# A two-layer gated cross-attention kernel with an expert mixture: first loads reordered, small loads moved, expert sums retiled

**Profiler page.** One profiled execution on the slowest core, in us unless ns is written; L12 is line 12 of the kernel. 1 busy time (PEld: TensorE's weight loads), 2 busy tenths in 40 slices (PEclk: granted clock), 3 DMA queues, 4 the chain that ended last, 5 costly groups with the idle time before them and its releaser, 6 DMA issues.

```text
span 449.8 us, 7684 instructions; the slowest of 8 cores (441.5 to 449.8 us)
## 1 busy us (share of the span) xinstructions
PE 386.0 (86%) x3266; PEld 236.7 (53%) x3266; DVE 156.5 (35%) x293; ACT 153.5 (34%) x250; POOL 7.8 (2%) x30
## 2 busy tenths in 40 slices
PE   2969989996997898969899999968969768879695
PEld 2967658774665557736455455424534234324343
DVE  2534788673766982233221111110001001010012
ACT  3354765873865783433222121201000110101100
POOL 2000000001001000002000000000000000000000
PEclk9979999996999566998999999975675887585769
DMA  7699246387699409409799999999999999999993
GB/s 186 213 349 335 81 141 251 105 262 256 203 355 373 189 5 397 165 1 342 259 329 345 335 350 349 347 337 329 325 344 350 348 348 346 342 334 315 352 396 99
DMA packets 20475, 124.69 MB, mean 277 GB/s; under 512 B 3110, under 2 KB 4470, under 8 KB 5850
## 3 DMA queue, kind: packets, MB, share of 16 engines
q1 hardware_dynamic: 20442, 124.20, 79.5%
HBM read 123.99 MB, written 0.20 MB: 276 GB/s over the span
## 4 chain that ended last, share of the span: by engine, by line
DMA 36%; PE 16%; DVE 1%; ACT 0%; issue 0%; SPq 0%
DMA ring<-in_moe_gate 30%; DMA ring<-in_moe_down 6%; PE moe_fb L1217 6%; PE moe_gu L1194 6%; PE moe_ob L135 1%; PE moe_yb L1194 1%; PE moe_rb L1194 1%; SPq L1127 0%; PE moe_gu L1178 0%; PE moe_fb L1277 0%; PE moe_ob L1253 0%; DVE KT L1347 0%; PE moe_yb L1163 0%; PE moe_fb L1186 0%; ACT KT L1296 0%
## 5 line engine op out<-in xcount | busy, mean ns | idle before, releaser
L1194 PE MATMUL moe_gu<-ring,V 128*32 128x512 f32 x512 | 82.1, 721 | 12.2 <-DMA ring<-in_moe_gate 11.5
L1217 PEld LDWEIGHTS moe_fb<-both,KT 128*128 128x128 f32 x512 | 72.5, 226 | 33.5 <-issue 31.6
L1369 DVE COPY KT<-moe_gu 128x512 f32<-128x512 f32 x32 | 22.1, 692 | 193.0 <-PE moe_gu L1194 193.0
L1217 PE MATMUL moe_fb<-both,KT 128*128 128x24 f32 x512 | 75.6, 299 | 0.5 <-ACT KT L1302 0.5
L1302 ACT COPY KT<-moe_gu 128x512 f32<-128x512 f32 x32 | 18.6, 586 | 110.7 <-PE moe_gu L1194 110.7
L505 PE MATMUL trunk_big<-w,ctxT 128*128 128x512 f32 (+1 forms) x144 | 43.3, 452 | 0.0
L1194 PEld LDWEIGHTS moe_gu<-ring,V 128*32 128x32 f32 x512 | 12.6, 117 | 45.1 <-issue 41.3
L505 PEld LDWEIGHTS trunk_big<-w,ctxT 128*128 128x128 f32 (+1 forms) x144 | 28.7, 207 | 12.1 <-issue 5.1
L1194 PE MATMUL moe_yb<-ring,hT 128*32 128x512 f32 x128 | 22.0, 766 | 6.8 <-DMA ring<-in_moe_down 5.9
L1308 ACT ACTIVATE sg<-moe_fb 128x96 f32<-128x96 f32 x32 | 8.0, 250 | 58.2 <-PE moe_fb L1217 58.2
L260 ACT ACTIVATE work<-trunk_big 128x1200 f32<-128x1200 f32 x16 | 18.7, 1172 | 22.4 <-PE trunk_big L252 22.4
(11 more groups left out here) (207 smaller groups left out, 422.5 us busy)
## 6 DMA issues: line engine op xcount, KB each, us to landing
ring<-in_moe_gate SPq DMA_DIRECT2D x32, 1024.0 KB, 31.7
ring<-in_moe_up SPq DMA_DIRECT2D x32, 1024.0 KB, 32.1
ring<-in_moe_down SPq DMA_DIRECT2D x31, 1024.0 KB, 32.6
ring<-in_ffn SPq DMA_DIRECT2D x12, 1024.0 KB, 6.8
ring<-in_kv SPq DMA_DIRECT2D x3, 1024.0 KB, 17.9
ring<-in_wq SPq DMA_DIRECT2D x2, 1024.0 KB, 10.9
ring<-in_wo SPq DMA_DIRECT2D x2, 1024.0 KB, 12.4
ring<-in_ctx SPq DMA_DIRECT2D x4, 361.0 KB, 8.2
```

The lines of the kernel that those rows point to most:

```text
L1194: last = nc.tensor.matmul(bank[t * ST:(t + 1) * ST, :], operand(t), w[:, t * BANK:(t + 1) * BANK], start=start, stop=stop)
L1217: last = nc.tensor.matmul(fb[:, p % 2, at:at + CAP], parts[:, 2 * (p % 2) + k, t * P:(t + 1) * P], both[:], start=True, stop=True)
L1369: nc.vector.tensor_copy(parts[:, 2 * (p % 2) + 1, :], gu[:, (2 * p + 1) % 3, :]).then_inc(up_out, 1)
```

**Old kernel.**

| what | value |
| --- | --- |
| median of three runs | 453.79 us (453.08 to 454.64) |
| profiled execution's own time, and its slowest core's span | 451.77 us, 449.8 us (others 441.5 to 445.6) |
| TensorE busy | 386.0 us, 86% of the span |
| VectorE busy, ScalarE busy | 156.5 us, 153.5 us |
| moved by DMA | 124.69 MB, mean 277 GB/s |
| L1217 (sums and transposes, 128x24 each), 512 instructions | 75.6 us busy, 299 ns each |
| L1369 and L1302 (copies of up and gate products out of PSUM) | 692 ns on VectorE, 586 ns on ScalarE, 32 of each |
| granted TensorE clock of the core, mean | 0.851 |

**Reference program.**

```python
x = x + tanh(g_xattn[0]) * cross_attention(layernorm(x), ctx)      # 16 heads of 32: softmax(q @ k.T / sqrt(32)) @ v, four 512x512 weights
x = x + tanh(g_ffn[0])   * ternary_ffn(layernorm(x))               # weights rounded to -1, 0, 1 times a scale; inner width 2048
x = x + tanh(g_xattn[1]) * tempered_attention(layernorm(x), ctx)   # a small network sets each head's temperature from its scores
x = x + tanh(g_ffn[1])   * expert_choice(layernorm(x))             # 8 experts; each takes its 24 best rows:
    # h = silu(rows @ w_gate[e].T) * (rows @ w_up[e].T);  y = h @ w_down[e].T;  out[rows] += gating * y
```

**Modification.** The first quarters are issued in one run and `x` after them; the values' weights come before the query weights, the `cols` biases after the values' weights. Gates and the first output bias move to behind the sixth feed-forward piece, the small network's loads and the second output bias to behind six expert pieces. The gates' tanh moves later in ScalarE's program. In the expert stage, both products leave PSUM by VectorE's transposes of 32x32 blocks (the gate's copy was ScalarE's), and `turn` puts `both` (now 32 columns) on TensorE as the weights in four groups of 32 columns, each with 96 moving columns.

```diff
-PLAN = [("wq", 0, 3), ("w", 1, 4), ("f", 0, 5), ...
+PLAN = [("w", 1, 4), ("wq", 0, 3), ("f", 0, 5), ...
...
-                quarter("w", 0)
-                quarter("ctx", 0)
-                quarter("w", 1)
-                quarter("ctx", 1)
-                sp.dma_start(S.X[0:NQ, :], A["x"]).then_inc(x_in, 16)
-                for i in (2, 3):
+                for i in range(DC):
                     quarter("w", i)
                     quarter("ctx", i)
-                sp.dma_start(S.cols[:].rearrange("p l k c -> p (l k c)"), A["cols"]).then_inc(cols_in, 16)
-                sp.dma_start(S.gates[:, 0:2], A["g_xattn"].broadcast_to([P, 2])).then_inc(gates_in, 16)
-                sp.dma_start(S.gates[:, 2:4], A["g_ffn"].broadcast_to([P, 2])).then_inc(gates_in, 16)
+                sp.dma_start(S.X[0:NQ, :], A["x"]).then_inc(x_in, 16)
                 for kind, n, _ in PLAN:
                     load(kind, n)
+                    if (kind, n) == ("w", 1):
+                        sp.dma_start(S.cols[:].rearrange("p l k c -> p (l k c)"), A["cols"]).then_inc(cols_in, 16)
                     if (kind, n) == ("f", 3):
                         sp.dma_start(S.bias_rows[:], A["bv"].rearrange("l o (c p) -> (l o c) p", p=P)).then_inc(bias_v_in, 16)
-                for layer in range(2):
-                    sp.dma_start(S.bias_o[layer][:], A["bo"][layer].broadcast_to([P, D])).then_inc(bias_o_in, 16)
-                (the six loads of the small network, w1 to b3)
+                    if (kind, n) == ("f", 5):
+                        sp.dma_start(S.gates[:, 0:2], A["g_xattn"].broadcast_to([P, 2])).then_inc(gates_in, 16)
+                        sp.dma_start(S.gates[:, 2:4], A["g_ffn"].broadcast_to([P, 2])).then_inc(gates_in, 16)
+                        sp.dma_start(S.bias_o[0][:], A["bo"][0].broadcast_to([P, D])).then_inc(bias_o_in, 16)
...
                 expert_pieces(3, 6, own_slots=False)
+                (the six loads of the small network, w1 to b3)
+                sp.dma_start(S.bias_o[1][:], A["bo"][1].broadcast_to([P, D])).then_inc(bias_o_in, 16)
                 load("wo", 1)
                 expert_pieces(6, 8)
...
@@ ScalarE, trunk: after the first keys, and again after the values of layer 0
-                act.wait_ge(gates_in, 32)
-                nc.scalar.activation(S.tanh_g[:], S.gates[:], ACT.Tanh).then_inc(gates_done, 1)
...
                 values_out(V0 + 5)
+                act.wait_ge(gates_in, 32)
+                nc.scalar.activation(S.tanh_g[:], S.gates[:], ACT.Tanh).then_inc(gates_done, 1)
...
@@ VectorE, trunk
-                for i in range(3):
+                for i in range(DC):
                     queries_rest(i)
                 dve.wait_ge(x_in, 16)
                 norms[0].statistics(link)
-                queries_rest(3)
...
@@ expert stage, GpSimd: `both` is summed over 32 columns of each group (it was 24)
@@ expert stage, TensorE, turn
-                        for t in range(4):
-                            at = (4 * k + t) * CAP
-                            last = nc.tensor.matmul(fb[:, p % 2, at:at + CAP], parts[:, 2 * (p % 2) + k, t * P:(t + 1) * P], both[:], start=True, stop=True)
+                        blocks = parts[:, 2 * (p % 2) + k, :].rearrange("r (t g s) -> r g t s", t=4, g=4)
+                        for g in range(4):
+                            last = nc.tensor.matmul(fb[g * ST:(g + 1) * ST, p % 2, 4 * k * CAP:4 * (k + 1) * CAP], both[:], blocks[:, g, :, 0:CAP], start=True, stop=True)
...
@@ expert stage: ScalarE's gate copy goes, VectorE transposes both
-                    nc.scalar.copy(parts[:, 2 * (p % 2), :], gu[:, 2 * p % 3, :]).then_inc(gate_out, 1)
+                    nc.vector.transpose(parts[:, 2 * (p % 2), :], gu[:, 2 * p % 3, :]).then_inc(gate_out, 1)
-                    nc.vector.tensor_copy(parts[:, 2 * (p % 2) + 1, :], gu[:, (2 * p + 1) % 3, :]).then_inc(up_out, 1)
+                    nc.vector.transpose(parts[:, 2 * (p % 2) + 1, :], gu[:, (2 * p + 1) % 3, :]).then_inc(up_out, 1)
```

More of the change, by code:

```diff
@@ L57 @@
 FIRST_HALVES = {("w", 0): 0, ("ctx", 0): 1, ("ctx", 1): 2}
-PLAN = [("wq", 0, 3), ("w", 1, 4), ("f", 0, 5), ("f", 1, 6), ("f", 2, 0), ("f", 3, 1), ("w", 2, 2), ("f", 4, 4), ("f", 5, 3), ("f", 6, 5), ("f", 7, 6),
+PLAN = [("w", 1, 4), ("wq", 0, 3), ("f", 0, 5), ("f", 1, 6), ("f", 2, 0), ("f", 3, 1), ("w", 2, 2), ("f", 4, 4), ("f", 5, 3), ("f", 6, 5), ("f", 7, 6),
         ("f", 8, 0), ("f", 9, 1), ("wo", 0, 2), ("f", 10, 4), ("f", 11, 3), ("w", 3, 5)]
@@ L443, in _ @@
                 expert_pieces(3, 6, own_slots=False)
+                sp.dma_start(S.w1_all[:].rearrange("p o j -> p (o j)"), mlp["w1"].broadcast_to([P, 3 * DM])).then_inc(mlp_in, 16)
+                sp.dma_start(S.w2T[:, 0:DM], mlp["w2T"]).then_inc(mlp_in, 16)
+                sp.dma_start(S.w3_col[:], mlp["w3"]).then_inc(mlp_in, 16)
+                sp.dma_start(S.b1_col[:], mlp["b1"]).then_inc(mlp_in, 16)
+                sp.dma_start(S.b2_col[:], mlp["b2"]).then_inc(mlp_in, 16)
+                sp.dma_start(S.b3_all[:], mlp["b3"].broadcast_to([P, 1])).then_inc(mlp_in, 16)
+                sp.dma_start(S.bias_o[1][:], A["bo"][1].broadcast_to([P, D])).then_inc(bias_o_in, 16)
                 load("wo", 1)
@@ L957, in _ @@
                         dve.wait_ge(gates_done, 1)
-                        dve.wait_ge(bias_o_in, 32)
+                        dve.wait_ge(bias_o_in, 16)
                         Q.scale_output_bias(0)
@@ L1015, in _ @@
                 Q.normalise(dve, link, norms[2])
+                dve.wait_ge(bias_o_in, 32)
                 Q.scale_output_bias(1)
@@ L1096, in mixture_stage @@
         scatter = keys[:, 4 * BANK:4 * BANK + NE * NQ].rearrange("p (e q) -> p e q", e=NE)
-        both = sb("both", [P, CAP])
+        both = sb("both", [P, ST])
         sg = sb("sg", [P, 2, 4 * CAP])
@@ L1144, in _ @@
                 nc.gpsimd.memset(hT[:, :, :, CAP:ST], 0.0).then_inc(zeros_done, 1)
-                nc.gpsimd.tensor_tensor(both[:], S.ident[:, 0:CAP], S.ident[:, ST:ST + CAP], ALU.add).then_inc(pool_own, 1)
+                nc.gpsimd.tensor_tensor(both[:], S.ident[:, 0:ST], S.ident[:, ST:2 * ST], ALU.add).then_inc(pool_own, 1)
                 for k in range(2, 4):
                     pool.wait_ge(pool_own, k + 2)
-                    nc.gpsimd.tensor_tensor(both[:], both[:], S.ident[:, k * ST:k * ST + CAP], ALU.add).then_inc(pool_own, 1)
+                    nc.gpsimd.tensor_tensor(both[:], both[:], S.ident[:, k * ST:(k + 1) * ST], ALU.add).then_inc(pool_own, 1)
             @block.tensor
@@ L1316, in _ @@
                 for n, (matrix, p) in enumerate(ORDER):
-                    if matrix == "gate":
-                        gate_leaves(n, p)
                     if matrix == "up" and p >= 1:
@@ L1363, in _, with gate_leaves @@
                 last.then_inc(gated_ready, 1)
+                def gate_leaves(n, p):
+                    dve.wait_ge(w_used, n + 1)
+                    if p >= 2:
+                        dve.wait_ge(turn_mm, p - 1)
+                    nc.vector.transpose(parts[:, 2 * (p % 2), :], gu[:, 2 * p % 3, :]).then_inc(gate_out, 1)
                 def up_leaves(n, p):
@@ L1378, in _ @@
                 for n, (matrix, p) in enumerate(ORDER):
+                    if matrix == "gate":
+                        gate_leaves(n, p)
                     if matrix == "up":
```

**After the run.** New time over old: 0.9931, so faster.

The kernel after takes 450.06 us (median of seven runs, 449.16 to 452.13). In the same session the kernel before took 454.64 us (seven runs, 451.80 to 455.09). The ratio is 0.9931, with a 95% interval of 0.9906 to 0.9957: 3.1 us faster, between 2.0 and 4.3. In its profiled execution the slowest core had a span of 448.2 us where it was 449.8 before. But the other seven cores, 441.5 to 445.6 us before, now lie between 443.7 and 446.8. In this pair of executions the ordinary core gained nothing; the slowest one did.

What follows compares the result with a forecast made beforehand. The expert stage was taken as bound by its DMA weight stream, whose start waits for the trunk's end. Terms 0.3 + 3.5 + 1.5 gave about 5.3 us saved, so 448.5 us, range 444.0 to 452.3.

Steps and rivals of the forecast that it cites:

- the early values' weights: Trunk, first attention: the 1 MB piece one place earlier removes TensorE's idle before the transposes; net about 3.5 us.
- the rounds' end: End of the first attention's rounds: small loads just issued may delay TensorE; up to 4 us returns, 1.5 us counted.
- the expert stage: Retiled sums and transposes made cheaper: almost nothing, perhaps 0.3 us at the stage's head, as weight pieces set the pace.
- The end stage is a stream of weights: Expert stage from about 202 us: DMA at 1.00 share streams 1 MB pieces while TensorE can wait; cheaper sums buy perhaps 0.3 us.
- The strongest way to a loss: Expert stage: slow VectorE transposes make gate and up products wait for their bank; about 458 us; chance of slower 0.06.
- the 9.1 us of a pair of products: Expert stage: three weight pieces at 3.0 us each set a pair's time; the retiled sums take 2.4 us of TensorE in it.
- the wait for a later piece: Trunk: the fourth feed-forward piece's arrival does not move, which takes back about 1 us of the earlier first scores.
- The clock of 0.72: Trunk, transposes after the idle: 12 products ran in 5.47 us at this granted clock; perhaps 1 to 2 us to regain.
- Whatever the trunk saves moves the stream one for one: Before the expert stage: the next pieces wait for the trunk to end, so its savings move the whole stream equally.

**Why the prediction was right, and where a step was mis-sized.**

The forecast was 448.5 us, 5.3 faster, with a range of 444.0 to 452.3; measured were 450.06 us and a ratio of 0.9931, 3.1 us faster. Direction and range hold. The sum behind it (3.5 us for the early values' weights, 1.5 for the rounds' end, 0.3 for the expert stage) gave its largest term to the wrong place, so that the total came near is in part luck.

The main cause of the outcome is the end of the first attention's rounds. Before, eight small loads (two output biases and the six of the small network) were queued there, ahead of expert pieces. On the core looked at most closely they, and the pieces around them, kept the DMA engines 98.8% busy with 1,069 data packets in 8.7 us, 528 of them under 512 B, in the time in which most cores got TensorE's next block of instructions. There it landed 36.0 us after the start of the rounds; on the cores that were not long it landed after 27.2 to 32.3 us. TensorE stopped inside a group of small products for 3.1 us without any wait shown, and afterwards ran at a granted clock of 0.70 for 5.5 us (part of the time at 1.2 GHz), with 6 products in 2.80 us instead of 1.67. Moving only those loads gave a ratio of 0.9960 (interval 0.9925 to 0.9995; 447.99 us against 450.29 by the means). With only those loads put back into the finished kernel no gain was left that could be measured (ratio 0.9988, interval 0.9951 to 1.0025). Over eight profiled kernels, 13 of 32 cores took more than 38 us for the stretch from the first of the rounds to the residual sum with the loads there, 2 of 32 without. All 67 pauses of TensorE of over 1.3 us that these traces show without a semaphore, from 40 us on, ended 0.8 to 1.6 us after an instruction block had landed.

The Trainium skill, in Runtime: NRT & Kernel Launch, section Instruction fetch mechanics, says that instructions are refilled in blocks of 16 KiB over a DMA queue that the sequencer drives itself. The trace agrees, with 26 packets and 0.43 MB on the queue of instruction blocks, 16.5 KB each. The same section calls the cost of crossing a block "mostly hidden". Here the pauses at the end of these rounds were up to 3.1 us, on some of the cores that took long, and the measurement decides.

Point by point:

- The end stage is a stream of weights that starts when the trunk ends, so TensorE work saved in it is worth nothing. Right. With the expert stage alone retiled, TensorE's busy time fell from 386.0 to 341.3 us and the ratio was 0.9990 (interval 0.9930 to 1.0049). In the kernel after, the DMA share from 250 to 300 us is 0.99 while TensorE is busy for 28.45 us of the 50. The 0.3 us counted for it cannot be told from zero.
- The strongest way to a loss was that VectorE's transposes would be too slow and stretch the 9.1 us of a pair of products. It did not come: the transposes take 717 ns, the copies took 692.
- The values' weights one place earlier bring 3.5 us, as the first scores come 4 us earlier and the wait for a later piece takes back about 1 (which makes 3, not 3.5). This is the step that failed: a term of the sum that was sized on one core. The wait was real, it was removed, and the slowest core's first scores came 3.3 us earlier. (The clock of 0.72 that the prediction gives to the 12 products behind the wait is the mean of 30 to 40 us; while they ran it was 0.50, so this core's loss there was real too.) But the weights landed at 20.7 to 25.1 us on the other seven cores, where at most 1.7 us were lost in waiting. Over 32 cores with the old early order the first scores start at 33.6 us on average, over 32 cores with the new one at 33.7; without the finished kernel, whose first products ran at a lower clock (told at the very end), it is 33.3, so 0.3 us earlier. The finished kernel without the rounds' end move is 0.5 us faster than before by its ratio, 2.2 at most, and that includes this whole term.
- The pause at the rounds' end may be due to the small loads just issued; 1.5 us of a possible 4 were counted. Right: moving those loads alone gave 1.8 us by the ratio (0.2 to 3.4), 2.3 by the means. By the ratios that is 0.40% of a whole gain of 0.69%, the largest part that was found.
- Whatever the trunk saves moves the stream one for one. Nearly right for the core: in the kernel with the loads put back, the four cores that took more than 38 us for the rounds (40.0 on average) ended at 445.9 us on average, and the others (35.8) at 441.3: 4.2 us in the one, 4.6 in the other. Over all 64 cores, each against its kernel's mean, a residual sum 1 us later went with an end 0.75 us later. It does not hold for the time, which is that of the slowest of eight cores: a saving counts only where it hits the core that ends last. Moving those loads shortened the average core by 0.9 us (442.9 against 443.8) and the longest core of each die by 1.9 (445.4 against 447.3).

What stays open: which DMA engine's queue held the block back, and for how long it had been asked for, cannot be seen in the records. Whether it is the number of small packets or merely more queued work was not tried. Moving the gates' loads and their tanh as well, in the kernel before, gave 0.9888 (0.9809 to 0.9966) from two executions; whether the gates add to the gain is not separated, but with every part of the change except the eight loads it was 0.9988. How much the early order is worth on the rare core with late weights was not measured; a wait of over 2 us for them occurred on one of the 32 cores profiled with the old order.

**What to carry to other kernels.**

The time is that of the slowest core, so read a stretch on every core before pricing a wait: one that only the slowest core shows may be chance, and removing it then gives the difference to the next slowest at most. When TensorE stops inside a run of equal instructions with no semaphore to blame, look for the queue of instruction blocks in that window, and for what fills the DMA engines just before. Loads of a few bytes per partition are cheap in bytes but not in packets (the eight here were about 500); try them in another place, and not together in front of a stage that many engines are waiting to leave.

**What the runs showed of the hardware that was not expected.**

Instruction blocks can be late by microseconds when data loads fill the DMA engines: over 64 cores the second block to land more than 18 us after the start of the first attention's rounds came between 27.2 and 36.0 us after that start, and every core on which it came after 32.4 us took over 38 us for the stretch. Similar pauses stand in the second attention's rounds too, and they also end just after a block has landed: in the kernel before 1.9 to 3.5 us on five cores between 171 and 176 us, and in the kernel after 2.1 to 2.8 us on four, with shorter ones on others. The change does not remove them.

A short pause can cost more than itself: two cores that paused for only 0.6 us in a group of small products were then granted 0.50 of the clock for 3.4 us, and took 38.5 us for a stretch that took 35.5 to 36.8 on the other six cores of the same kernel.

In the profiled execution of the kernel after, the granted clock stood at 0.81 in the window from 20 to 30 us on all eight cores, though TensorE was busy without a break. On core 1 the window is

```profile
20.00:30.00 10.00, 9.94 (x54) 9.51 (x53) 4.92 (x9) 5.13 (x10) 0.00 (x0) 0.81 0.99 341
```

On this core the clock record is one piece at 0.81 from 18.6 to 33.7 us, neither full speed nor half. The keys' first products took 18.5 to 19.5 us on its eight cores, 18.9 on average; in the seven other kernels they took 17.5 to 18.9, with means of 18.0 to 18.4, and the clock from 20 to 30 us was 1.00 on 54 of 56 cores. Among those kernels are the one with the same early order and the eight loads put back, and the one with the same loads and the old expert stage. They ran in other sessions, so it does not follow from the order of the loads alone, and what caused it was not found.
